# A cross-attention layer with a scan: the first context loaded, normalised, transposed and copied in two halves

## The diff under test

The first context is loaded by two DMAs of 128 KB, the first on SyncE's queue and the second on ScalarE's, ahead of the state's load; each has its own semaphore, and the statistics of a chunk wait for that chunk alone. For the first sequence each normalised chunk raises the semaphore, and TensorE transposes a chunk when it is there. The context's second half of columns is transposed into `unit[0][:, 0]` in place of `bank`, and VectorE, not ScalarE, copies it out, behind its normalising of the state. The keys wait for both copies.

```diff
-            load_c(0)
+            sp.dma_start(c_in[:, 0, 0], ctx_in[0, 0:P]).then_inc(c_first[0], 16)
...
         @block.scalar
         def _(act):
+            act.dma_start(c_in[:, 0, 1], ctx_in[0, P:T]).then_inc(c_first[1], 16)
             act.dma_start(x_in[:, 0], x[0].rearrange("(c p) h -> p c h", p=P)).then_inc(x_loaded[0], 16)
...
                 act.wait_ge(cT_psum, b + 1)
-                for k in range(NG):
+                for k in range(NG if b else 1):
                     last = act.activation(cnT[b % 2][:, k], bank_of("context", b)[:, k], ACT.Identity,
...
             def statistics(src, b, first, loaded, stat, moments):
-                dve.wait_ge(loaded, 16)
                 for c in range(NC):
+                    dve.wait_ge(loaded[c % len(loaded)], 16)
                     ins = dve.bn_stats(stat1[:, b, first + c], src[:, b, c])
...
                 for c in range(NC):
                     m = first + c
-                    last = dve.tensor_scalar(src[:, 0, c], src[:, 0, c], mv1[:, 0, m, 0:1], rstd1[:, 0, m:m + 1],
-                                             ALU.subtract, ALU.mult)
-                last.then_inc(done, 1)
+                    dve.tensor_scalar(src[:, 0, c], src[:, 0, c], mv1[:, 0, m, 0:1], rstd1[:, 0, m:m + 1],
+                                      ALU.subtract, ALU.mult).then_inc(done, 1)
 
             context_statistics(0)
             state_statistics(0)
             normalise(c_in, 2, c_rstd[0], c_normed[0])
             normalise(x_in, 0, x_rstd[0], x_normed[0])
             dve.wait_ge(vecs_in, 16)
+            dve.wait_ge(cT_psum, 1)
+            dve.tensor_scalar(cnT[0][:, 1], unit[0][:, 0], g1[:, 1:2], beta1[:, 1:2], ALU.mult, ALU.add)\
+                .then_inc(c_second_half, 1)
             dve.wait_ge(xT_psum, 1)
...
-            def transposes(src, b, dst):
+            def transposes(src, b, halves, normed):
                 for c in range(NC):
+                    pe.wait_ge(normed, 1 if b else c + 1)
                     for k in range(NG):
-                        last = pe.transpose(dst[:, k, P * c:P * c + P], src[:, b, c, P * k:P * k + P], ident[:])
+                        last = pe.transpose(halves[k][:, P * c:P * c + P], src[:, b, c, P * k:P * k + P], ident[:])
                 return last
...
+                halves = [dst[:, 0], unit[0][:, 0] if b == 0 else dst[:, 1]]
...
             def keys(b):
                 pe.wait_ge(wkv_in, 16)
                 pe.wait_ge(cT_done, b + 1)
+                if b == 0:
+                    pe.wait_ge(c_second_half, 1)
```

More of the change, by code:

```diff
@@ L133, in xattn_seq_kernel @@
         c_loaded = sems("c_loaded", B)
+        c_first = sems("c_first", NC)
+        c_second_half = sem("c_second_half")
         x_loaded = sems("x_loaded", B)
@@ L477, in context_statistics @@
             def context_statistics(b):
-                statistics(c_in, b, 2, c_loaded[b], c_stat[b], c_moments[b])
+                statistics(c_in, b, 2, [c_loaded[b]] if b else c_first, c_stat[b], c_moments[b])
             def state_statistics(b):
-                statistics(x_in, b, 0, x_loaded[b], x_stat[b], x_moments[b])
+                statistics(x_in, b, 0, [x_loaded[b]], x_stat[b], x_moments[b])
             def maximum(s, g, u):
@@ L660, in take_units @@
                         pe.wait_ge(max_done if before == "scores" else exp_done, 4 * s1 + 2 * g1_ + (i - NS) % 2 + 1)
-            def transposes(src, b, dst):
+            def transposes(src, b, halves, normed):
                 for c in range(NC):
+                    pe.wait_ge(normed, 1 if b else c + 1)
                     for k in range(NG):
-                        last = pe.transpose(dst[:, k, P * c:P * c + P], src[:, b, c, P * k:P * k + P], ident[:])
+                        last = pe.transpose(halves[k][:, P * c:P * c + P], src[:, b, c, P * k:P * k + P], ident[:])
                 return last
             def context_transposed(b):
-                pe.wait_ge(c_normed[b], 1)
-                transposes(c_in, b, take_bank("context", b)).then_inc(cT_psum, 1)
+                dst = take_bank("context", b)
+                halves = [dst[:, 0], unit[0][:, 0] if b == 0 else dst[:, 1]]
+                transposes(c_in, b, halves, c_normed[b]).then_inc(cT_psum, 1)
             def x_transposed(b):
-                pe.wait_ge(x_normed[b], 1)
-                transposes(x_in, b, take_bank("x", b)).then_inc(xT_psum, 1)
+                dst = take_bank("x", b)
+                transposes(x_in, b, [dst[:, 0], dst[:, 1]], x_normed[b]).then_inc(xT_psum, 1)
             def keys(b):
```

## The computation

```python
x = layernorm(x0, g1, beta1)             # x0: 32 x 256 x 256
base_n = layernorm(ctx, g1, beta1)       # ctx: 32 x 256 x 256
x = x0 + mha(x, base_n)                  # queries from x, keys and values from base_n, 8 heads of 32
xn = layernorm(x, g2, beta2)
U = (xn @ W_in.T + b_in) @ Bmat
# 256 sequential steps: s = silu(s @ A.T) + u_t
x = x + states @ Cmat
out = x + (ctxb.mean(axis=1) @ W_prog.T + b_prog)
```

## Where the time went without the edit

| what | value |
|---|---|
| time, median of 3 | 210.69 us (210.45 to 211.02) |
| profiled execution: its own time | 209.79 us |
| its span on the slowest core (core 6) | 207.7 us |
| cores 0, 3, 4, 7: span, mean granted clock | 204.1, 204.0, 204.6, 204.1 us; 0.995 to 0.999 |
| cores 1, 2, 5, 6: span, mean granted clock | 206.9, 206.8, 206.6, 207.7 us; 0.986 or 0.987 |
| core 6: 13 identity multiplications end, first transpose starts | 7.46 us, 9.55 us |
| core 6: two copies `cnT` on ScalarE | from 10.31 us, 1.02 us |
| core 6: two halves of the context normalised | from 8.77 us, 0.73 us |
| core 4: first context's statistics start; keys of batch 0 | 4.74 us; from 9.74 us, 1.96 us |

### One profiled run, no edit

One profiled execution on the slowest core, in us unless ns is written; L12 is line 12 of the kernel. 1 busy time (PEld: TensorE's weight loads), 2 busy tenths in 40 slices (PEclk: granted clock), 3 DMA queues, 4 the chain that ended last, 5 costly groups with the idle time before them and its releaser, 6 DMA issues.

```text
span 207.7 us, 8209 instructions; the slowest of 8 cores (204.0 to 207.7 us)
## 1 busy us (share of the span) xinstructions
PE 196.7 (95%) x3746; PEld 123.1 (59%) x3746; DVE 66.8 (32%) x179; ACT 79.6 (38%) x319; POOL 36.3 (17%) x45
## 2 busy tenths in 40 slices
PE   7599999999999889999999999999999999999992
PEld 7477778777777556566566556546547546343231
DVE  1665954542519512324224123114113112200000
ACT  2033387656561653333333333333333333333330
POOL 2239976000008200200201101100100200200000
PEclk9969999999999999999999999999999999999997
DMA  5999400000000000000001000000000001000000
GB/s 111 291 269 233 119 0 0 3 0 5 0 3 3 3 3 3 3 3 28 3 3 28 3 5 28 3 3 28 3 5 28 6 0 32 0 3 27 3 0 25
DMA packets 5682, 6.85 MB, mean 33 GB/s; under 512 B 464, under 2 KB 5136, under 8 KB 5648
## 3 DMA queue, kind: packets, MB, share of 16 engines
q1 hardware_dynamic: 5232, 5.81, 10.4%
q10 hardware_dynamic: 416, 0.52, 1.1%
HBM read 5.28 MB, written 1.05 MB: 30 GB/s over the span
## 4 chain that ended last, share of the span: by engine, by line
PE 90%; DMA 3%; DVE 3%; ACT 2%; issue 1%; DVEq 0%; ACTq 0%
PE unit L859 33%; PE unit L1073 12%; PE bank L808 6%; PE bank L682 4%; PE bank L872 4%; PE unit L896 4%; PE unit L733 4%; PE unit L714 4%; PE bank L692 4%; PE bank L700 4%; DMA c_in<-in_ctx 3%; PE unit L907 2%; PE bank L665 2%; PE bank L852 2%; PE bank L802 1%
## 5 line engine op out<-in xcount | busy, mean ns | idle before, releaser
L859 PE MATMUL unit<-packed 128*32 128x192 f32 (+3 forms) x510 | 111.5, 313 | 0.0
L451 ACT ACTIVATE yu<-unit 64x4 f32<-64x4 f32 x255 | 43.5, 170 | 84.8 <-PE unit L1073 84.8
L1073 PEld LDWEIGHTS unit<-yu,packed 128*32 128x32 f32 x1020 | 36.8, 108 | 58.9 <-ACT yu L451 50.2
L1073 PE MATMUL unit<-yu,packed 128*32 128x4 f32 x1020 | 59.2, 183 | 0.6 <-DVE yu L612 0.6
L859 PEld LDWEIGHTS unit<-packed 128*32 128x32 f32 x510 | 42.6, 110 | 0.0
L808 PE MATMUL bank<-v_aug,probs_exp 128*32 128x33 f32 x896 | 31.6, 202 | 0.0
L322 POOL TENSOR_TENSOR rstd<-rstd,minus_half 128x1 f32<-128x1 f32 x8 | 4.4, 552 | 97.7 <-DVE rstd L602 97.7
L487 DVE TENSOR_REDUCE neg_max<-unit 128x4 f32<-128x1024 f32 x16 | 19.0, 1221 | 3.5 <-PE unit L714 3.5
L808 PEld LDWEIGHTS bank<-v_aug,probs_exp 128*32 128x32 f32 x896 | 19.7, 110 | 0.4 <-issue 0.4
L376 ACT ACTIVATE probs_exp<-unit 128x1024 f32<-128x1024 f32 x16 | 15.8, 1022 | 4.8 <-PE unit L737 4.8
L896 PE MATMUL unit<-packed,oT 128*32 128x128 f32 x224 | 12.3, 281 | 0.0
(11 more groups left out here) (115 smaller groups left out, 202.0 us busy)
## 6 DMA issues: line engine op xcount, KB each, us to landing
c_in<-in_ctx SPq DMA_DIRECT2D x4, 256.0 KB, 8.6
resid<-in_x SPq DMA_DIRECT2D x4, 256.0 KB, 9.5
out<-out_sb SPq DMA_DIRECT2D x8, 128.0 KB
x_in<-in_x SPq DMA_DIRECT2D x3, 256.0 KB, 8.8
packed<-in_pack SPq DMA_DIRECT2D x1, 736.0 KB, 10.7
wkv<-in_wkvT SPq DMA_DIRECT2D x1, 512.0 KB, 8.3
x_in<-in_x ACTq DMA_DIRECT2D x1, 256.0 KB, 6.3
wq<-in_wqT ACTq DMA_DIRECT2D x1, 256.0 KB, 7.4
```

Of the source, the lines that this page charges most:

```text
L451: act.activation(yu[0:S, t // TO, :, t % TO], z_bank, ACT.Silu).then_inc(y_ready, 1)
L859: pe.matmul(clock_bank[:, 0:columns], aT2[:, 0:HD], woT[:, 0, 0:columns], start=True, stop=True, tile_position=(0, P - HD))
L1073: z = pe.matmul(z_bank[HD * i:HD * i + HD], aT2[:, HD * i:HD * i + HD], yu[:, (t - 1) // TO, :, (t - 1) % TO], start=True, stop=True, tile ...
```

## Measured

New time over old: 1.040, so slower.

The changed kernel takes 219.69 us (median of 6 executions, 218.37 to 220.22) against 210.86 us (209.66 to 211.62), a ratio of 1.040 with a 95% interval of 1.034 to 1.046: 4% slower. Its profiled execution took 218.37 us with a span of 216.3 us on core 7; before it was 209.79 us and 207.7 us.

What follows compares the result with a forecast made beforehand. The prediction took the slowest core's chain of loads, statistics, normalising, transposes and copies to set when the keys start. Its terms, +0.3 and -0.3 us, summed to about 0: 210.5 us, range 208.9 to 211.6.

Steps and rivals of the forecast that it cites:

- The context lands about 1 us sooner: Start, before the first scores: both context loads land about 1 us sooner, but VectorE still takes the state's statistics before normalising.
- The state lands at 7.9 us and costs 0.3 us: ScalarE's queue: behind 128 KB the state's load lands at about 7.9 us, 0.3 us after its statistics started before.
- The halved work gives back 0.3 us, which cancels the state's delay: Ahead of the keys: about 0.2 us from the state's transposes, 0.2 us let through from the copies; summed as -0.3.
- The keys start where they did, at 11.5 us on the slowest core: First keys on the slowest core: +0.3 and -0.3 sum to about 0, so the start of 11.48 us stays.
- A kept clock gives 1.4 us back: First keys: TensorE's earlier transposes may keep the clock up, returning 1.4 us, less about 0.3 for the second batch's statistics.
- The strongest way to slower: the state lands late, 211.5 us: Start: the state's load lands near 8.6 us, VectorE idles until then, time 211.5 us; slower had chance 0.28.

## Looking back

### Why the prediction was wrong

The forecast was 210.5 us and no measurable change, with a range up to 211.6 us and chances of faster and of slower each under 0.4. Measured were 219.69 us, 4% more than before, outside the range. The main cause, outright: with the context split over two queues, pairs of neighbouring cores are granted only 0.81 of TensorE's full clock from about 14 us to about 174 us, and such cores have spans of 215.7 to 216.3 us where the others of the same execution have 205.4 to 206.9. The two loads put alone into the kernel before gave 218.64 us, with the 0.81 in 4 of 5 executions; the halved work put in alone gave 209.36 us, with none in 10; the kernel before on the same chip had it in 2 of 25. That the clock and not the loads' own timing takes the time is shown by the changed kernel with the keys made to wait also for the second sequence's context: 210.99 us on that chip, with the 0.81 in 1 of 12 executions. Why the two loads bring the 0.81 stays open.

Step by step:

- **The context lands about 1 us sooner.** Right in direction, too small for the slowest core. There its statistics began at 4.07 us after and at 6.49 us before, and over the eight cores at 3.39 to 4.25 us in place of 4.16 to 6.49. The spread within a pair shrank with it, from 0.6 to 2.3 us to at most 0.7 us.
- **The state lands at 7.9 us and costs 0.3 us.** Wrong in sign for the slowest core. It was taken from two landings on ScalarE's queue (7.0 and 8.6 us, whose middle is 7.8) as if the bytes ahead on that queue set the time. The latest statistics of the state began at 5.97 us, where the slowest core before began them at 7.63. The load took 3.6 to 4.8 us from issue over the cores with 128 KB ahead of it, and 3.7 to 6.3 us with nothing ahead.
- **The halved work gives back 0.3 us, which cancels the state's delay.** Its two parts, 0.2 and 0.2 us, add up to 0.4. Put in alone, the halved work made the kernel 0.4% faster (209.36 against 210.34 us); there was no delay to cancel.
- **The keys start where they did, at 11.5 us on the slowest core.** Wrong: they started at 9.24 to 10.68 us over the cores, against 9.15 to 11.48. That is sooner for the slowest core, but not for those that had been early. The forecast gave the load of the key and value weights (`wkv`) no part in the sum, and it became the last thing waited for, for 0.37 to 2.45 us.
- **A kept clock gives 1.4 us back.** This step failed, and it is the one that made the outcome: the sum knew no clock below full after the start. The return itself is real: keys took 1.99 us in place of 3.41, and the two loads alone, in their one execution without the 0.81, took 207.49 us against 210.34 us, 1.4% less. But the forecast took a kept clock as pure gain. In the changed kernel no pair kept the full clock to the end: 13 of 24 went to 0.81, and each of the 11 others had a core with the mean clock of a fall to 0.50. In its profiled execution the core that did neither had a span of 205.4 us, the three that fell 206.7 to 206.9, and the four at 0.81, none of which had fallen, 215.7 to 216.3. So the fall costs some 1.4 us and the 0.81 some 10.
- **The strongest way to slower: the state lands late, 211.5 us.** Not what happened. The slower end came from a clock level that the page before does not show at all, and that 5 of 57 executions of that kernel have.

The forecast also took the clock as each core's own affair. The 0.81 came to both cores of a pair, 0/1, 2/3, 4/5 or 6/7, never to one of them alone, in all 28 cases in the changed kernel and the experiments. Whether a pair had fallen first does not tell all: in the kernel before, 7 pairs were at 0.81 and 11 kept the full clock, and with the two loads alone 7 and 12, so the loads may do no more than make pairs without a fall common (210 of 228 pairs fell before, 1 of 20 with the loads alone). Against that stands that it was 13 and 0 with the whole change and 0 and 7 with the halved work alone. Whether a kernel meets it isn't settled by both cores being at full clock: 39 of 40 pairs of the changed kernel with 24 identity multiplications at the start had that, none went to 0.81, and it took 208.79 us, 0.5% faster than before. Nor, as it seems, by a step from idle: with the gap ahead of the keys filled by 8 identity multiplications, 4 of 20 pairs still went. What no run contradicts outright is a reading by the time at which the dense keys, queries and values begin with the clock kept: in the profiled executions both cores of a pair that keep the clock begin before about 10.4 us in the kernels that are hit often, and one of them at 10.7 us or later in the kernels with a kept clock that are nearly clear (with 13 multiplications in that gap, 0 of 40). That is not shown: the later kernels also have more of these identity multiplications, 8 and 13 in the gap were run on different chips, and an early start does not always bring the 0.81 (with the halved work alone 7 pairs kept the full clock and none went). Open as well is what the chip senses.

### What to carry to other kernels

Look at the granted clock of every core before a cheap idle stretch near the start is taken out: here the half clock was the lesser cost (some 1.4 us against 10), and a change of one or two microseconds ahead of 15 us went with another clock for 160 us. When a result is some 4% slower with no wait grown to match, compare clocks core by core and count executions, since one profile can show the rare case (here 207.49 us beside four of about 218.7). And look for the gain in the parts: the halved work alone took 209.36 us, and the whole change took 208.79 us once it had 24 identity multiplications at the start in place of 13, both against 210.34.

### What the runs showed of the hardware that was not expected

- A third level of TensorE's clock, 0.81, came at about 14.2 us to the two cores of a pair and left at about 174 us with TensorE as busy as before (4.00 of 4 us ahead of it, 4.00 of 4 us behind it on core 7). It cost these cores some 10 us of span.
- It took pairs of cores and could leave the other pair of the same die alone: 0.858 and 0.858 beside 0.996 and 0.986. In other executions both pairs of a die had it.
- A context load of 256 KB on one queue made its core wait until 4.16 to 6.49 us, with the cores of a pair 0.6 to 2.3 us apart; as two loads of 128 KB on two queues it was there at 3.39 to 4.25 us, at most 0.7 us apart in a pair.
- 128 KB put ahead of a 256 KB load on its queue did not set when that load landed: it took 3.6 to 4.8 us from issue over the eight cores, without them 3.7 to 6.3 us. On cores 0, 3 and 7, where it had been quickest (3.7 to 3.8 us), it became slower (4.0 to 4.8 us); on the four slowest it became quicker. So landings of two loads on one core were no scale for a third.
